# Two message stages: marks and attention weights read one operand from PSUM, turned edge attributes use one bank

**Profiler page.** One profiled execution on the slowest core, in us unless ns is written; L12 is line 12 of the kernel. 1 busy time (PEld: TensorE's weight loads), 2 busy tenths in 40 slices (PEclk: granted clock), 3 DMA queues, 4 the chain that ended last, 5 costly groups with the idle time before them and its releaser, 6 DMA issues. The chain is left out here.

```text
span 3733.0 us, 50509 instructions
## 1 busy us (share of the span) xinstructions
PE 2895.9 (78%) x13204; PEld 2171.3 (58%) x13205; DVE 1772.4 (47%) x3400; ACT 916.5 (25%) x1573; POOL 2055.6 (55%) x2019
## 2 busy tenths in 40 slices
PE   6466677888788743999934899999999987649991
PEld 4244455565565543666623777888888854425551
DVE  5466676776666681111155344444444554611114
ACT  5200000000000132322243322222222224613230
POOL 0677777777776165222204777777777720642330
PEclk9688888898998955999967999999999998779996
DMA  4555555555444134222254555555555410432226
GB/s 156 164 149 150 152 157 147 148 147 145 144 137 130 56 125 176 82 80 77 79 187 146 158 155 153 152 153 154 153 151 149 140 34 2 153 123 86 81 83 223
DMA packets 313359, 489.08 MB, mean 131 GB/s; under 512 B 55129, under 2 KB 213146, under 8 KB 312986
## 3 DMA queue, kind: packets, MB, share of 16 engines
q0 software_dynamic: 95232, 263.59, 23.8%
q1 hardware_dynamic: 205736, 208.39, 17.9%
q10 hardware_dynamic: 12244, 15.62, 1.3%
HBM read 404.97 MB, written 82.42 MB: 131 GB/s over the span
## 5 line engine op out<-in xcount | busy, mean ns | idle before, releaser
L568 POOL DMA_INDIRECT room<-h_table,src_idx x784 | 860.1, 1097 | 360.6 <-issue 237.4
L2077 POOL DMA_INDIRECT em_msg<-xn_table,src_idx x784 | 775.3, 989 | 341.0 <-issue 240.4
L1041 PE MATMUL at_ps<-room,at_member 128*128 128x264 f32 x2336 | 661.2, 436 | 70.3 <-DVE room L906 41.9
L1041 PEld LDWEIGHTS at_ps<-room,at_member 128*128 128x128 f32 x2336 | 473.2, 212 | 205.1 <-DVE room L906 73.8
L2158 PE MATMUL em_psa<-em_msg,em_member 128*128 128x256 f32 x2336 | 520.3, 379 | 1.9 <-DVE acc L2108 1.9
L2158 PEld LDWEIGHTS em_psa<-em_msg,em_member 128*128 128x128 f32 x2336 | 444.3, 190 | 61.9 <-DVE acc L2108 2.2
L2151 PE MATMUL em_pse<-em_We,em_attr_t 128*128 128x256 f32 x1552 | 374.3, 397 | 58.0 <-DVE em_msg L2102 58.0
L2102 DVE TENSOR_TENSOR em_msg<-em_pse,em_msg 128x1024 f32<-128x1024 f32 x196 | 230.8, 1219 | 326.2 <-DMA em_msg<-xn_table,src_idx 326.1
L2204 ACT ACTIVATE em_msg<-em_msg 128x1024 f32<-128x1024 f32 x196 | 207.3, 1058 | 712.3 <-DVE em_msg L2102 705.1
L2151 PEld LDWEIGHTS em_pse<-em_We,em_attr_t 128*128 128x128 f32 x1552 | 300.6, 199 | 109.1 <-DVE em_msg L2102 68.9
L1720 POOL DMA_INDIRECT y_table<-room,m0e_dest x112 | 107.4, 959 | 323.2 <-DVE room L1740 317.9
(11 more groups left out here) (374 smaller groups left out, 3557.8 us busy)
## 6 DMA issues: line engine op xcount, KB each, us to landing
at_dst_row<-dst_flat SPq DMA_DIRECT2D x98, 512.0 KB, 5.1
em_attr<-in_edge_attr_dram SPq DMA_DIRECT2D x97, 512.0 KB, 4.5
room<-x_sorted SPq DMA_DIRECT2D x57, 516.0 KB, 3.5
room<-h_table,src_idx POOLq DMA_INDIRECT x784
at_resets<-reset_flat SPq DMA_DIRECT2D x784, 8.0 KB
cn_rows<-y_table SPq DMA_DIRECT2D x7, 1792.0 KB, 10.2
em_msg<-xn_table,src_idx POOLq DMA_INDIRECT x784, 2.8
m1c_rows<-y_table ACTq DMA_DIRECT2D x7, 1792.0 KB, 10.5
```

What stands on the lines that cost most here:

```text
L568: pool.indirect_dma_start(msg[:, s, j, :], None, mem.h_table[:, :], bass.IndirectOffsetOnAxis(ap=mem.src_idx[:, c:c + 1].bitcast(u32), axi ...
L1041: ins = nc.tensor.matmul(ps_a[:, which, 0:MSG], member[which][:, j, :], msg[:, s, c, :], start=(j == 0), stop=False)
L2077: pool.indirect_dma_start(msg[:, s, j, :], None, mem.xn_table[:, :], bass.IndirectOffsetOnAxis(ap=mem.src_idx[:, c:c + 1].bitcast(u32), ax ...
```

**Starting point.**

| what | before |
|---|---|
| time, median of 3 | 3739.98 us (3738.95 to 3741.27) |
| the profiled execution: time, span | 3734.81 us, 3733.0 us |
| PE, POOL, DVE, ACT busy over the span | 78%, 55%, 47%, 25% |
| marks in attention (L811) | 146, mean 1282 ns |
| `weigh` (L906) | 196, mean 1214 ns |
| marks in the edge stage (L2088) | 146, mean 1277 ns |
| exponentials of the weights on ACT (L1117), 200 to 1200 us | 43, mean 434 ns |
| DVE's wait for the gathers before the scores (L843), 200 to 1200 us | 147.3 us in 42 steps |
| PE's wait for the scores (L1011), 200 to 1200 us | 90.7 us in 42 steps |

**Computes.**

```python
# layer 0, graph attention, 8 heads of 32
e     = leaky_relu(a_src[src] + a_dst[dst], 0.2)
e_exp = exp(e - segment_max(e, dst)[dst])
out   = relu(segment_sum(h[src] * e_exp / segment_sum(e_exp)[dst], dst) + bias)
# layer 1, messages with edge attributes (128 wide)
msg   = relu(x[src] + edge_attr @ W_edge + b_edge)
agg   = segment_sum(msg, dst)
```

**Change tried.**

- In both stages the row 0..127 that `mark` compares with is copied once into a bank of PSUM (`places`), and every mark reads it there.
- In attention ACT computes the exponential of the weights twice: into the gathered rows as before (their sums are needed), and into PSUM (`weight_of`), from where `weigh` reads its second operand. `places` and `weight_of` lie in one bank, so marks wait until the ACT write under way is done (`weighted`). The bank comes from `ps_r`, whose eight columns move into the bank of `ps_c`.
- In the edge stage the bank for `places` comes from the turned attributes, which now have one bank: PE turns half a batch, multiplies half of the batch before, and so on, and ACT copies the first half before its two relus and the second half behind them.

```diff
@@ attention, names of PSUM
-        ps_r = ctx.enter_context(nc.psum_tensor("at_psr", [P, 512], fp32))
+        ps_w = ctx.enter_context(nc.psum_tensor("at_psw", [P, 512], fp32))
+        spread_of = ps_c[:, 2 * VW:2 * VW + HEADS]
+        weight_of, places = ps_w[:, 0:P], ps_w[:, P:2 * P]
@@ attention, DVE
+            nc.vector.tensor_copy(places, mem.iota_row[:, :]).then_inc(made, 1)
             def mark(dst, b, t):
-                return nc.vector.scalar_tensor_tensor(dst[:, :, :], mem.iota_row[:, :].unsqueeze(1).to_broadcast([P, CB, P]),
+                return nc.vector.scalar_tensor_tensor(dst[:, :, :], places.unsqueeze(1).to_broadcast([P, CB, P]),
                                                       col(mem.neg_base, t),
                                                       cols(mem.dst_e, b * CB, CB).unsqueeze(2).to_broadcast([P, CB, P]),
                                                       op0=ALU.subtract, op1=ALU.is_equal)
...
             def mark_first(k, p, first):
                 b = 2 * k + p
+                dve.wait_ge(weighted, k + 1)
                 dve.wait_ge(first_read, b + 1)
                 mark(member[p], b, first).then_inc(first_ready, 1)
...
                 nc.vector.tensor_tensor(part[:, :, 0:HD], part[:, :, 0:HD],
-                                        part[:, :, HD:HW].to_broadcast([P, HC * HEADS, HD]), ALU.mult).then_inc(msg_done, 1)
+                                        weight_of[:, quarter * HC * HEADS:(quarter + 1) * HC * HEADS].unsqueeze(2)
+                                        .to_broadcast([P, HC * HEADS, HD]), ALU.mult).then_inc(msg_done, 1)
...
                     with dve.Fori(1, count) as r:
+                        if has(1, k):
+                            dve.wait_ge(weighted, k + 2)
                         dve.wait_ge(more_read, further + r)
                         mark(member[2], 2 * k + p, tile_of(first, r)).then_inc(more_ready, 1)
@@ attention, ACT
-                nc.scalar.activation(weight_col(s), shift[:, :, :], ACT.Exp).then_inc(weighted, 1)
+                nc.scalar.activation(weight_col(s), shift[:, :, :], ACT.Exp)
+                nc.scalar.activation(weight_of.rearrange("p (c h) -> p h c", h=HEADS), shift[:, :, :], ACT.Exp).then_inc(weighted, 1)
@@ edge stage
-        ps_t = pb("pst", [P, 2, HC * P])
+        ps_t = pb("pst", [P, HC * P])
+        places = pb("psp", [P, 512])[:, 0:P]
...
             def body(b, s, i):        # PE
-                if last_plus(2, b):
-                    turn(b + 2, s, 2 * i + s // 2 + 1, slot_read)
-                if last_plus(1, b):
-                    edge_linear(b + 1, s + 1)
+                for h in range(2):
+                    if last_plus(2, b):
+                        turn(b + 2, s, 2 * i + s // 2 + 1, h, slot_read)
+                    if last_plus(1, b):
+                        edge_linear(b + 1, s + 1, h)
...
             def body(b, s, i):        # ACT
+                if last_plus(2, b):
+                    take_attr(b + 2, s, 0)
                 for h in range(2):
                     half = slice(h * HC, (h + 1) * HC)
                     act.wait_ge(add_done, 2 * b + (h + 1))
                     nc.scalar.activation(msg[:, s, half, :], msg[:, s, half, :], ACT.Relu).then_inc(relu_done, 1)
                 if last_plus(2, b):
-                    take_attr(b + 2, s)
+                    take_attr(b + 2, s, 1)
```

More of the change, by code:

```diff
@@ L807, in _ @@
             nc.vector.memset(bound[:, :, :], -BIG).then_inc(made, 1)
-            dve.wait_ge(made, 2)
+            nc.vector.tensor_copy(places, mem.iota_row[:, :]).then_inc(made, 1)
+            dve.wait_ge(made, 3)
             def mark(dst, b, t):
-                return nc.vector.scalar_tensor_tensor(dst[:, :, :], mem.iota_row[:, :].unsqueeze(1).to_broadcast([P, CB, P]),
+                return nc.vector.scalar_tensor_tensor(dst[:, :, :], places.unsqueeze(1).to_broadcast([P, CB, P]),
                                                       col(mem.neg_base, t),
@@ L914, in rescale @@
                 of_tile = tile_at(acc, first).rearrange("p (h w) -> p h w", w=HW)
-                nc.vector.scalar_tensor_tensor(of_tile, ps_r[:, 0:HEADS].unsqueeze(2).to_broadcast([P, HEADS, HW]), 1.0, of_tile,
+                nc.vector.scalar_tensor_tensor(of_tile, spread_of.unsqueeze(2).to_broadcast([P, HEADS, HW]), 1.0, of_tile,
                                                op0=ALU.add, op1=ALU.mult).then_inc(rescaled, 1)
@@ L1035, in spread_scale @@
                 pe.wait_ge(first_ready, 2 * k + 1)
-                nc.tensor.matmul(ps_r[:, 0:HEADS], member[0][0:1, 0, :], scale_1[:, :], start=True, stop=True).then_inc(scale_spread, 1)
+                nc.tensor.matmul(spread_of, member[0][0:1, 0, :], scale_1[:, :], start=True, stop=True).then_inc(scale_spread, 1)
             def products(which, k, s, p, half):
@@ L2022, in phase_edge_messages @@
         member = [sb(f"member{k}", [P, CB, P]) for k in range(3)]
-        ps_t = pb("pst", [P, 2, HC * P])
+        ps_t = pb("pst", [P, HC * P])
+        places = pb("psp", [P, 512])[:, 0:P]
         ps_e = [pb(f"pse{s}", [P, HC, D]) for s in range(2)]
         ps_a = pb("psa", [P, 2, 512])
-        cleared, w_in, part_in = sem("cleared"), sem("w_in"), sem("part_in")
+        cleared, w_in, part_in, placed = sem("cleared"), sem("w_in"), sem("part_in"), sem("placed")
         tr_done, at_ready, e_done = sem("tr_done"), sem("at_ready"), sem("e_done")
@@ L2083, in _ @@
             dve.sem_inc(acc_done, 1)
+            nc.vector.tensor_copy(places, mem.iota_row[:, :]).then_inc(placed, 1)
             nc.vector.memset(acc[:, :, 0:D], 0.0).then_inc(cleared, 1)
+            dve.wait_ge(placed, 1)
             dve.wait_ge(cleared, 1)
             def mark(dst, b, t):
-                return nc.vector.scalar_tensor_tensor(dst[:, :, :], mem.iota_row[:, :].unsqueeze(1).to_broadcast([P, CB, P]),
+                return nc.vector.scalar_tensor_tensor(dst[:, :, :], places.unsqueeze(1).to_broadcast([P, CB, P]),
                                                       col(mem.neg_base, t),
@@ L2133, in _, with turn, edge_linear @@
             pe.wait_ge(w_in, 16)
[L2135 to L2152, removed]
+            def turn(b, s, i, h, free=None):
+                if h == 0:
+                    pe.wait_ge(attr_in[s % 2], 16 * (i + 1))
+                pe.wait_ge(at_ready, 2 * b + (h + 2))
+                for j in range(HC):
+                    ins = nc.tensor.transpose(ps_t[:, j * P:(j + 1) * P], attr[:, s % 2, h * HC + j, :], mem.ident[:, :])
+                    if h == 0 and j == 0 and free is not None:
+                        ins.then_inc(free, 1)
+                ins.then_inc(tr_done, 1)
+            def edge_linear(b, s, h):
+                pe.wait_ge(at_ready, 2 * b + (h + 3))
+                pe.wait_ge(add_done, 2 * b + (h - 1))
+                for j in range(HC):
+                    c = h * HC + j
+                    ins = nc.tensor.matmul(ps_e[h][:, j, :], attr_t[:, s % 2, c * P:(c + 1) * P], We[:, :], start=True, stop=True)
+                ins.then_inc(e_done, 1)
             def products(bank, marks, s, b):
@@ L2159, in products @@
                 return ins
-            turn(0, 0, 0)
-            turn(1, 1, 0)
+            for b in range(2):
+                for h in range(2):
+                    turn(b, b, 0, h)
             for h in range(2):
@@ L2188, in _, with take_attr @@
             act.sem_inc(at_ready, 2)
-            def take_attr(b, s):
-                for h in range(2):
[L2192 to L2198, removed]
+            def take_attr(b, s, h):
+                act.wait_ge(tr_done, 2 * b + (h + 5))
+                act.wait_ge(e_done, 2 * b + (h + 1))
+                nc.scalar.activation(attr_t[:, s % 2, h * HC * P:(h + 1) * HC * P], ps_t[:, :], ACT.Copy).then_inc(at_ready, 1)
+            for b in range(2):
+                for h in range(2):
+                    take_attr(b, b, h)
             def body(b, s, i):
+                if last_plus(2, b):
+                    take_attr(b + 2, s, 0)
                 for h in range(2):
```

**Forecast.** The prediction took POOL's gathers to bound both stages, with PE taking over late. From 3740 us it took 69 in attention and 6 in the edge stage: 3665 us, between 3620 and 3712.

**After the run.** New time over old: 0.9871, so faster.

| | before | after |
|---|---|---|
| time, median of 6 runs each | 3740.07 us (3737.13 to 3741.27) | 3691.4 us (3687.97 to 3695.94) |
| ratio | | 0.9871, 95% interval 0.9858 to 0.9884 |
| the profiled execution: time, span | 3734.81 us, 3733.0 us | 3695.69 us, 3693.7 us |

The change gains 48.7 us, 1.3%. The two profiled executions differ by only 39 us, the one of before being among its fastest and the one of after among its slowest; differences between traces are stated within stages for that reason. Outside the two stages the trace of after takes 11 us more, 4 of them before attention's first step has rescaled and 6.5 behind the edge stage, where no instruction was changed and the granted TensorE clock was 0.84 in place of 0.86.

A forecast was written before the change was run, and what follows sets the result against it.

The forecast's parts named there:

- POOL sets the pace of both stages: Attention and edge stage: both go by POOL's gathers, with a floor of 1.25 us against means of 1.097 and 0.989.
- I take 60% of 115: 69 us: Attention: of the gathers' 115 us excess over the floor, 60% can be kept, a gain of 69 us.
- The share of the early two thirds: Attention: the early two thirds can follow nearly fully; later PE with its waits on DVE takes over.
- The wait for the second exponential: Attention, later steps: marks of further tiles also wait for a second exponential of about 0.43 us.
- The edge stage, 6 us: Edge stage: of 31 us gather excess, 6 us are kept as gain.
- The reason given: Edge stage, late part: PE is busy for 199.75 of 200 us, where marks are many.
- The interleaved turning neither adds PE work nor waits long: Edge stage: the interleaved turning adds no PE work and no long waits; no term of its own in the sum.
- The other side: Both stages: PSUM doesn't free POOL for marks, waits add about 1 us per step, relus stall PE; 3760 us; slower 0.06.

**Why the prediction was right in kind, and its terms off in size.**

**The main cause.** A gather that begins while DVE runs an instruction with two operands in SBUF goes on only when that instruction ends. The two kinds of such instruction in attention are `weigh`, which multiplies gathered rows by their weights, and the marks, which build 0/1 matrices. In the trace before, 217 gathers began inside one, and 203 of them ended between 0.80 and 0.85 us after the instruction's end, however long they had waited; of the rest, seven began in its first 0.08 or last 0.02 us and took their usual 0.95 us, and seven ended later. What attention's gathers took over 0.945 us each, summed, is their excess here: 119 us, of which those 217 made 111. With one operand in PSUM the gathers inside the same instructions have an excess of 4 us in all. That this is the gain, and not the rearrangement beside it, is shown by the kernel with all of the change but the operands back in SBUF: it took 3776.4 us, against 3691.4 us with them in PSUM and 3740.1 us before.

**A page on this.** The Trainium skill's page "SBUF — State Buffer", section "Who interferes with whom", says that a VectorE instruction with two SBUF inputs contends with a GpSimd instruction that reads SBUF, and that one with a single SBUF input outside the two-port modes doesn't. The traces agree, with the 0.82 us and the 0.95 us above. The same section infers that two-input `tensor_tensor` leaves descriptor generation alone. By that alone, `weigh` (a `tensor_tensor`) would have held back no gather; here 87 of them began inside it and lost 56.6 us, and the measurement decides.

**That POOL sets the pace of both stages** was right for attention's first two thirds and the first part of the edge stage. Steps 0 to 27 of attention went from 598.3 to 551.2 us, 47 us less, where the excess of their gathers fell by 49.5 us.

**"I take 60% of 115: 69 us" was too much.** This is the term that failed: of the excess, 115 us in its count, the prediction kept 69, by reason that the early two thirds of the stage follow nearly fully and the rest little. The excess did fall, by 784 x 0.117 = 92 us, but attention's steps shortened by 38 us. The share of the early two thirds was right: of attention's 49 steps, those from 0 to 32 held 76 us of it. But of these 76 us only 60 fell, since gathers are also held by instructions that the change leaves alone (10 of the 16 us left are inside two that write bf16, see the last section), and the 60 were worth 50 us: steps 0 to 27 shortened by nearly what fell in them, steps 27 to 32 by 3 us of 11. The 31 us that fell in steps 32 to 48 were worth nothing, as the prediction had it. These steps take 393 to 394 us before, with only marks and with only `weigh` from PSUM, at an excess of 40, 33 and 30 us, and 396 us at 16 us. POOL waits for slots there; no engine is full (PE 80 of 100 us, DVE 69, from 950 to 1050 us after the change), and a wait taken from DVE shortens them, so they go by a chain through DVE, which was not followed further. The other 12 us that were missing are a cost that the sum left out.

**The wait for the second exponential** (the marks wait until ScalarE has written the weights into the same bank of PSUM) was named, with 0.43 us, but not put into the sum as a cost. Steps 32 to 48 became 11.8 us longer, and 9.4 of these are this wait: DVE idles about 0.8 us before the first mark of a further tile in a step, in just the part where DVE is on the path. With these marks reading SBUF again, and so without that wait, the steps take 395.8 us in place of 405.2 (the kernel 3683.5 us). The exponential itself costs nothing: with it but without any mark's wait they take 393.8 us.

**The edge stage, 6 us, was too little:** 12.5 us. From the first gather to the last POOL needed 29 us less; its last gather now ends 28 us before the stage does where it ended 11 us before, so 17 us went into a tail in which PE, which had been busy for 200 of 200 us, works off what has been gathered. The reason given (PE nearly full late) was right, the share kept was 12.5 of 29 us, 43%, where the prediction had 6 of 31, 20%.

**"The interleaved turning neither adds PE work nor waits long"** (in the edge stage, half a batch of attributes at a time) holds only with the marks' operand in PSUM: the stage takes 1014 us. With the operand in SBUF and the same turning it took 1037 us, 10 us longer than before, and the excess of its gathers was 44 us in place of 34, since they began earlier inside marks.

**The other side** (PSUM doesn't free POOL, the waits stay: 3760 us) didn't come, since PSUM does free it. What it would have cost can be read from the kernel with the operands in SBUF, all else kept: 3776 us.

So -47 and -3 us early in attention, +12 late, -12.5 in the edge stage: 51 us by the traces, 48.7 us by the medians, where 75 had been forecast. Attention's term was 31 us too high and the edge stage's 6 us too low, so the total came out nearer than its largest term.

**What to carry to other kernels.**

Where GpSimd issues gathers all the time, look for gathers longer than the shortest and ask what DVE ran when they began; moving one operand of that instruction to PSUM freed them here at no cost in DVE's own time (1208 ns in place of 1214, 1281 in place of 1282). Free all such instructions, or the gathers shift onto those that are left: marks alone brought 9 us in attention's early steps, `weigh` alone 18 us, both together 47. And what is paid for it in waits should be paid where DVE has slack: here one wait, in the part that gathers don't bind, gave back 9 of the 50 us that attention had gained.

**What the runs showed of the hardware that was not expected.**

- The blocking goes nearly one way. With only the marks from PSUM, a `weigh` with two SBUF operands that began while a gather was under way took 1.215 us, the others 1.210 us (127 and 69 of them), and DVE was not idle before any. In the trace before, a mark in whose first 0.08 us a gather began took 1.34 us in place of 1.28, and the gather its usual 0.94 us. A held gather needs 0.82 of its 0.95 us after the release. Both would fit a gather that needs what DVE holds only near its start; no run tests that.
- The marks in bf16 (`mark_t`, 1024 elements of one SBUF operand in 0.77 us, against 1.28 us for a mark) hold gathers too. Before they cost 1.9 us: of the 55 gathers that began inside one, 44 did so in its first 0.1 us, and all but one of these went on at once. After, 107 began inside one, 82 of them later than that, and all of these were held, for 19 us in all, the largest excess that is left. Why they now begin at other points wasn't tested, and neither was whether more speed could be had there. One of them, in the timeline after; it ends 0.82 us after the instruction:

```profile
624.78 0.75 DVE L831 TENSOR_SCALAR at_more_t<-at_dst_row,node_id 128x1024 bf16<-128x1024 f32 x1
...
625.09 1.26 POOL L568 DMA_INDIRECT room<-h_table,src_idx  x1 [0.30 <-issue]
```
